# First visits of an attention kernel: one step is made a block wider, and one block of context is split earlier

### Which function is being tuned?

```python
q = (inputs_q @ Wq).reshape(b, sq, H, HD) * (1.0 / np.sqrt(HD))
k = (inputs_kv @ Wk).reshape(b, skv, H, HD)
v = (inputs_kv @ Wv).reshape(b, skv, H, HD)
scores = jnp.einsum('bqhd,bkhd->bhqk', q, k)
attn = jax.nn.softmax(scores, axis=-1)
ctx = jnp.einsum('bhqk,bkhd->bqhd', attn, v).reshape(b, sq, H * HD)
return ctx @ Wo
...
x = x + _L0_xattn_ref(_layernorm(x, axis=-1), ctx_2048, Wq, Wk, Wv, Wo)
```

### Which lines change?

The third step (step 2, head pair 5) takes two blocks instead of one, and that pair's second visit (step 10) two instead of three, so that the number of steps stays at 136. Block 1's split stays in step 1, but ScalarE's `split_hi(1)` goes ahead of the third query's high half, and VectorE's three `split_lo(1, n)` go ahead of that query's low half. TensorE waits for a block's three low pieces one at a time. Block 5 is split a step earlier (10 for 11), as the rule for later blocks has it.

```diff
--- before.py
+++ after.py
@@ -49,7 +49,7 @@
 def make_steps():
 
 
-    first = {3: [1], 4: [1], 5: [1], 6: [2], 7: [2]}
+    first = {3: [1], 4: [1], 5: [2, 2], 6: [2], 7: [2]}
     last = {0: [2, 2], 1: [2, 2], 2: [2, 2]}
     steps = []
     at = [0] * NP
@@ -80,7 +80,8 @@
 def make_splits():
 
     at = [-1 if c == 0 else user(c, False) - 2 if c < RING else user(c - RING, True) + 1 for c in range(NCH)]
-    assert all(b - a >= 2 for a, b in zip(at, at[1:])) and all(user(c, False) - at[c] >= 2 for c in range(1, NCH))
+    at[1:3] = 1, 3
+    assert all(b - a >= 2 for a, b in zip(at, at[1:])) and all(user(c, False) - at[c] >= 1 + (c > 2) for c in range(1, NCH))
     return at
 
 
@@ -851,14 +852,15 @@
                     q_hi_blocks(1, 0, 3, q_hi0)
                     q_hi_blocks(1, 3, 4, q_hi)
                 elif k == 1:
+                    split_hi(1)
+                    q_copy(3)
                     q_hi_blocks(2, 0, 3, q_hi0)
-                    q_copy(3)
                     q_hi_blocks(2, 3, 4, q_hi)
                 elif k + 1 < NP:
                     q_hi_part(k + 1)
                 if ii < NP and k not in (1, 2):
                     q_copy(ii)
-                if k <= NP:
+                if k <= NP and k != 1:
                     split_hi(k)
                 if 0 <= k - ABS_AT < WP:
                     for n in (2 * (k - ABS_AT), 2 * (k - ABS_AT) + 1):
@@ -1228,6 +1230,8 @@
                 if k == 0:
                     q_lo_sums(1)
                 elif k == 1:
+                    for n in range(3):
+                        split_lo(1, n)
                     q_lo_part(2)
                 v.wait_ge(s4_done, k + 1)
                 max_head(k, 1)
@@ -1253,12 +1257,14 @@
                     link(nc.vector.tensor_scalar(wsc[:, 6:8], wsc[:, 2:4], 1.0 / (F * D), 1e-5, ALU.mult, ALU.max))
                     link(nc.vector.reciprocal(wsc[:, 4:6], wsc[:, 6:8]))
                 prob_sum(k, 0)
-                split_lo(k, 1)
+                if k != 1:
+                    split_lo(k, 1)
                 quant(k, 0)
                 decays(k, 0)
                 for n in range(1, 4):
                     prob_sum(k, n)
-                split_lo(k, 2)
+                if k != 1:
+                    split_lo(k, 2)
                 quant(k, 1)
                 halves_lo(k)
                 decays(k, 1)
@@ -1573,13 +1579,14 @@
                     pe.wait_ge(q_lo, k + 1)
                 if k:
                     pe.wait_ge(exp_done[0], k)
-                pe.wait_ge(ctx_lo, 3 * (a + w))
+                pe.wait_ge(ctx_lo, 3 * (a + w) - 2)
                 ii = k + 2
                 product(k, bank_a(k), A11, B11, True, False).then_inc(s1_done, 1)
                 if k > LAG and put_off(k - LAG - 1):
                     last_value(k - LAG - 1)
                 if k < 2:
                     pe.wait_ge(q_lo, k + 1)
+                pe.wait_ge(ctx_lo, 3 * (a + w) - 1)
                 product(k, bank_e(k), S1, T1, True, False).then_inc(s5_done, 1)
                 pe.wait_ge(a_copied, k + 1)
                 product(k, bank_b(k), S2, T2, False, False).then_inc(s6_done, 1)
@@ -1587,6 +1594,7 @@
                 if ii < NP:
                     q_heads(ii)
                 pe.wait_ge(u_copied, k + 1)
+                pe.wait_ge(ctx_lo, 3 * (a + w))
                 product(k, bank_b(k), S3, T3, False, False).then_inc(s7_done, 1)
                 pe.wait_ge(e_copied, k + 1)
                 product(k, bank_e(k), S4, B22, False, True).then_inc(s3_done, 1)
```

### What did one profiled run look like?

How to read it: one execution, slowest core, us unless ns; L and a number is a source line. 1 busy time by engine, 2 the same in 40 slices (tenths; PEclk the granted TensorE clock), 3 DMA queues, 4 the chain that set the end, 5 groups by cost and what they waited for, 6 DMA issues and landing times.

```text
span 1957.2 us, 46715 instructions
## 1 busy us (share of the span) xinstructions
PE 1921.0 (98%) x17449; PEld 1577.5 (81%) x17453; DVE 1617.4 (83%) x3461; ACT 1168.3 (60%) x2566; POOL 264.2 (13%) x459
## 2 busy tenths in 40 slices
PE   8999999999999999999999999999999999999996
PEld 7878987977977987977977987977977987987772
DVE  7878888888888888888888888888888888888756
ACT  6767676656656565656556565556556565656633
POOL 1011111111111111111111111111111111110000
PEclk9999999999999999999999999999999999999998
DMA  7779989788988889887878979787878879776970
GB/s 217 157 150 181 182 174 195 149 176 176 180 180 181 172 180 185 170 158 153 158 150 149 159 152 172 143 160 153 159 149 152 156 152 174 137 142 131 204 281 14
DMA packets 986913, 321.23 MB, mean 164 GB/s; under 512 B 895520, under 2 KB 970784, under 8 KB 985792
## 3 DMA queue, kind: packets, MB, share of 16 engines
q1 hardware_dynamic: 986688, 318.25, 80.4%
HBM read 80.55 MB, written 12.85 MB: 48 GB/s over the span
## 4 chain that ended last, share of the span: by engine, by line
PE 91%; DVE 4%; ACT 1%; issue 1%; DMA 1%; SPq 1%; ACTq 0%; POOL 0%; DVEq 0%; POOLq 0%
PE ps_v L1533 25%; PE ps_s L1518 24%; PE ps_w L1533 19%; PE ps_t L1518 19%; DVE pp L1146 1%; SPq L538 1%; DMA pt<-pp 1%; PE ps_t L1627 1%; PE ps_v L1637 1%; PE ps_v L1505 1%; PE ps_w L1492 1%; PE ps_s L1665 0%; DVE prob L1141 0%; PE ps_s L1465 0%; PE ps_s L1677 0%
## 5 line engine op out<-in xcount | busy, mean ns | idle before, releaser
L1518 PE MATMUL ps_s<-bulk 128*128 128x256 f16 (+2 forms) x4752 | 581.5, 272 | 0.9 <-DVE bulk L1081 0.7
L1533 PE MATMUL ps_v<-nring,pt 128*128 128x256 f16 x4704 | 580.9, 273 | 0.7 <-ACT acc L736 0.2
L1533 PEld LDWEIGHTS ps_v<-nring,pt 128*128 128x128 f16 x4704 | 457.8, 98 | 61.9 <-issue 1.2
L1518 PEld LDWEIGHTS ps_s<-bulk 128*128 128x128 f16 x4752 | 404.7, 98 | 110.1 <-DVE bulk L1081 0.9
L1518 PE MATMUL ps_t<-bulk 128*128 128x256 f16 (+2 forms) x3564 | 452.3, 272 | 8.2 <-DVE mx L1107 4.4
L1533 PE MATMUL ps_w<-nring,pt 128*128 128x256 f16 x3528 | 451.9, 273 | 2.1 <-ACT part_v L797 0.7
L1146 DVE SCALAR_TENSOR_TENSOR pp<-prob,pp 128x384 f16<-128x384 f32 (+4 forms) x680 | 423.6, 689 | 0.5 <-ACT pp L782 0.5
L782 ACT ACTIVATE pp<-prob 128x384 f16<-128x384 f32 (+4 forms) x680 | 372.0, 624 | 16.1 <-DMA pt<-pp 9.8
L1518 PEld LDWEIGHTS ps_t<-bulk 128*128 128x128 f16 x3564 | 300.6, 98 | 100.1 <-DVE mx L1107 8.7
L1533 PEld LDWEIGHTS ps_w<-nring,pt 128*128 128x128 f16 x3528 | 339.1, 98 | 51.9 <-issue 2.7
L771 ACT ACTIVATE prob<-ps_s,nmax 128x768 f32<-128x768 f32 (+2 forms) x136 | 119.0, 875 | 396.2 <-DVE nmax L1123 387.9
(11 more groups left out here) (217 smaller groups left out, 1425.8 us busy)
## 6 DMA issues: line engine op xcount, KB each, us to landing
stage<-in_ctx SPq DMA_DIRECT2D x196, 128.0 KB, 2.9
wst<-in_w SPq DMA_DIRECT2D x64, 256.0 KB, 3.2
wst<-in_vo SPq DMA_DIRECT2D x32, 256.0 KB, 2.8
bulk<-vo_d SPq DMA_DIRECT2D x16, 512.0 KB, 5.5
pt<-pp SPq DMA_TRANSPOSE x272, 5.7
vo_d<-wter SPq DMA_DIRECT2D x32, 128.0 KB, 2.3
vo_d<-wst SPq DMA_DIRECT2D x32, 128.0 KB, 2.2
tern_d<-wter SPq DMA_DIRECT2D x32, 128.0 KB, 2.9
```

The lines of the kernel that those rows point to most:

```text
L1518: ins = mm(out if n == 1 else out.rearrange("p (n m) -> p n m", m=P), q_part(e, qlo, a)[:, c * P:(c + 1) * P], t_moving(k, run, tlo, b, c) ...
L1533: ins = mm(dst, pt[:, tile:tile + P], n_part(c, clo, b), start=(first and n == 0 and plo == 0 and clo == 0), stop=(last and n == w - 1 and ...
```

### How long did it take before?

| | before |
|---|---|
| median of three runs | 1958.85 us (1958.77 to 1959.18) |
| the profiled execution | 1959.03 us |
| its span | 1957.2 us |
| TensorE busy | 1921.0 us, 98% |
| VectorE busy | 1617.4 us, 83% |
| ScalarE busy | 1168.3 us, 60% |
| TensorE in the chain that ended last | 91% |

### Did it help?

Run time stayed within half a per cent, up by 0.24%.

The change takes 1963.06 us (1962.57 to 1965.08, 11 runs) against 1958.85 us (1957.23 to 1959.72, 11 runs): 4.2 us more, a ratio of 1.0024 with a 95% interval of 1.0016 to 1.0032. It is slower. The profiled execution's span is 1962.1 us; TensorE's busy time hardly differs from the 1921.0 us of before, so nearly all of the added time is idle time.

What follows compares the result with a forecast made beforehand. The prediction took VectorE to hold up TensorE at the start and TensorE to bound from 150 us on. A start some 4.6 us late, less 4.5 given back in steps 10 and 12, meant no change: 1958.7 us, range 1956.0 to 1961.0.

Steps and rivals of the forecast that it cites:

- step 2 would start about 2.2 us later: Start of step 2: VectorE does block 1's low half (0.95 and twice about 0.69 us) ahead of the third query's 2.02 us.
- VectorE's work in step 1 would end when it did: End of VectorE's work in step 1: unchanged in time, so most of TensorE's later 1.33 us wait is swallowed.
- TensorE's later wait of 1.33 us for VectorE's maxima: Later in step 2: this wait was to swallow most of the delay from the late start.
- the moved 4.5 us of matmuls: Score and value matmuls of one block and head pair leave the dense part for the start; the total stays.
- the start end 4.6 us late: End of the kernel's start, with the moved value matmuls counted: some 4.6 us later than before.
- steps 10 and 12 give 4.5 back: Dense part: step 10 loses 2.3 us of score products and step 12 2.2 us of value matmuls.
- the absence of idle time between 150 and 200 us: From 150 us on TensorE has no idle time, so every matmul there was taken to count in full.
- 2.2 of moved products: Step 2: seven products at two blocks instead of one make 2.2 us more.
- the first values: Handover from step 2 to the first value matmuls: about 2.7 us late, 2.2 of which is moved work.
- 2.2 us of moved values: The pair's 21 value matmuls, about 0.107 us each, move 2.2 us from step 12 to step 4.
- The waits for the low pieces one by one: TensorE ahead of step 2: they open nothing, since the query's low half ends behind all three pieces.
- the extra block's VectorE work: Start, other side: sums, low halves and maxima, an estimated 2 us; if it also lengthens the start, 1963.1 us.

### Why was the prediction wrong?

The prediction said no change, 1958.7 us in a range up to 1961.0; the kernel took 1963.06 us.

The main cause is the late start of step 2, which the new order of step 1 makes: it puts block 1's three low pieces, 2.15 us of VectorE, ahead of the third query's low half, for which step 2 waits. With that order alone, at the old widths, the kernel took 1962.99 us where the kernel before took 1958.62; the whole change took 4.2 us more than before, the order alone 4.4. The times thus leave nothing for the widths. The traces, of one execution each, do: counted from step 1's first maximum, step 30 came 3.60 us later than in the kernel before with the order alone and 5.97 with the whole change. Most of the 2.4 us between them is block 5's earlier split (1.95 us, see below); why the times don't show them stays open.

That step 2 would start about 2.2 us later was right: counted from step 1's first maximum it is 2.07 us in the change and 2.06 in the order alone.

The step that failed is the one behind it: that VectorE's work in step 1 would end when it did, so that TensorE's later wait of 1.33 us for VectorE's maxima would swallow most of the delay. The wait stayed, at 1.35 us. VectorE's last work of step 1 is the low halves of the probabilities; they need ScalarE's high halves, which stand in ScalarE's order behind the copy of a query projection that TensorE makes in the middle of step 2. A late step 2 thus makes the end of VectorE's step 1 late: its low halves began at 40.81 us instead of 37.64, after 4.11 us of idle time, and the wait moved with them. ScalarE itself had idled 2.50 us for that projection. No run took the copy out of the way, so this link is read from the traces. A wait has slack for a delay only if the work it waits for doesn't hang on the delayed engine itself.

Two costs were not in the sum. The idle time ahead of step 2 grew from 0.74 to 1.95 us, and the granted clock, 1.00 until then, fell to 0.50 for about 3 us. With the order alone this made the stretch from the third to the fifth product of step 2 last 3.86 us for 2.52. There the first maximum of step 2 came 3.75 us later, counted from step 1's: 2.06 is the late start, 1.34 the clock and 0.34 lies behind the fifth product. The second, a collision of VectorE with GpSimd, showed when in that kernel 16 extra matmuls in the gap held the clock at 1.00: the stretch was back at 2.52 us, but the step's first maximum came only 0.58 us earlier, as more of VectorE's low halves now fell on GpSimd's sums for the next block. Two of the four that are 128 columns wide took 0.81 us, where each took 0.28 in the kernel before. That kernel still took 1962.31 us, 3.3 over the kernel before. How much of the difference is clock and how much GpSimd in the change itself, with its wider step 2, is not settled. The Trainium skill states in "SBUF — State Buffer", section "Who interferes with whom", that a VectorE instruction with two inputs in SBUF contends with a GpSimd instruction that reads SBUF. By that rule VectorE's low halves, with two inputs, lengthen beside the sums; the trace agrees, with the 0.81 us.

That the moved 4.5 us of matmuls would cancel was half right. The prediction had the start end 4.6 us late and steps 10 and 12 give 4.5 back. By step 5 the change lagged the kernel before by 7.8 us, counted from step 1; at step 13 it lagged 5.7, so only about 2.1 us came back. In step 10, now narrower, TensorE waited 1.43 us for ScalarE's copy, because block 5's split had moved up a step with the widths and stood ahead of that copy. With block 5's split put back to its old step the wait was gone, 3.7 us came back (7.50 to 3.79), and the kernel took 1962.05 us, 1.0 us less. The prediction had read the absence of idle time between 150 and 200 us as proof that every saved matmul counts in full; it shows only that TensorE was the slowest engine there, not by how much. Two further waits are new, and no run took them away: 1.28 us for a query's weights at 66.50 us, which the traces show in every kernel with the new widths (0.96 to 1.28 us), and 0.77 us for ScalarE's copy at 189.56 us.

The prediction's sum doesn't close on its own terms either: 2.2 us of delay and 2.2 of moved products, less all of the 1.33 us wait, make 3.1 us at the first values, not 2.7, and with 2.2 us of moved values 5.3, not 4.6. Less the 4.5 us given back that is 0.8 us over the kernel before, still inside its range, so the slip did not make the miss.

The waits for the low pieces one by one opened nothing, as forecast: step 2's idle time ends with the query's low half, behind all three pieces. One sentence of the prediction named 1963.1 us, for the case that the extra block's VectorE work, some 2 us, also lengthens the start. The time came out there by coincidence: the order alone, without that block, gave the same time, and from the order alone to the whole change the lag at step 5 grew by 4.1 us, no more than the 4.5 us of matmuls that were moved there.

The old order would not have saved the wide step. With the widths changed and block 1 split behind the query, step 2 waited 4.14 us for block 1's first low piece and the kernel took 1968.05 us, 9.0 over the kernel before. So the two edits do not add: 4.4 us for the order alone, 9.0 for the widths alone, 4.2 for both, and with the wide step the new order is the better one by 5.0 us. What step 2 lacks is VectorE time ahead of it, and the order chooses which operand comes last.

### What carries over to other kernels?

Before a wait is counted as slack, follow what releases it back to an engine that is not delayed; if the chain leads to the delayed engine, as here over ScalarE's order of work, the delay passes through whole. Idle time of zero on an engine says that it is the slowest, not how far ahead of the next it is: look at what the neighbours do in the shorter step before the saving is counted. Work that is done earlier also lets its successors start earlier, and these can fall on the chain, as GpSimd's sums did here.

### What did the runs show of the hardware that was not expected?

An idle time of 1.95 us on TensorE ahead of step 2 was followed by a granted clock of 0.50 for about 3 us; with 1.33 us, in the kernel before, the clock stayed at 1.00. With 16 extra matmuls ahead of step 2 it stayed there behind later gaps of 1.95 us (in the change) and 2.49 us (with the new order alone), while one of 2.38 us, in the kernel with the new widths alone, was followed by 0.50 again. So the length of a gap alone doesn't tell whether the clock falls.

VectorE's low halves of 128 columns, with both inputs in SBUF, took 0.28 us each in the kernel before, where no sum of GpSimd ran beside them. In the change and in five of the other kernels some began while one of GpSimd's sums was running: these took 0.81 to 0.83 us and ended about 0.15 us after that sum did, and the next one often took 0.28 us again. The sums beside them took 0.85 to 1.14 us, for about 0.73 us alone. So the two engines' instructions did not slow down evenly; one waited until the other's had ended.
